# A Trainium2 kernel of two attention layers: split of the maxima, layer norm, one rounding addition and gate times up move from VectorE to GpSimd

## The edit

Four pieces move from VectorE to GpSimd: the split of the maxima (four operations on VectorE, five on GpSimd), the layer norm of the feed-forward input, the addition that opens the rounding of that input, and the product of gate and up. Gate times up is now formed first, beside the tanh, and VectorE's one remaining operation multiplies it by tanh + 1. GpSimd takes the moved pieces in program order between its masks. VectorE waits for the split before it overwrites the maxima.

```diff
@@ -219,6 +219,7 @@
         vg = [w2([TT, HG, 32]) for _ in range(2)]
         mx = w2([2, CT, HG])
         mres = w2([CT, HG])
+        mneg = w2([CT, HG])
         mp = w2([2, CT, 3, HG], BF16)
         mT = w2([2, W], BF16)
         oc = w2([W])
...
-        X_STEPS, H_STEPS = 7, 7
+        X_STEPS, H_STEPS = 5, 6
...
             def take_gu(n, u):
                 act.wait_ge(gu_ready, 4 * n + u + 1)
                 if u == 0 and not (isinstance(n, int) and n == 0):
-                    act.wait_ge(hr_ready, n)
+                    act.wait_ge(hgu_ready, n)
+                    act.wait_ge(tanh_ready, n)
...
-            def fp4_end(y, e, dst, scale):
-
-                nc.gpsimd.tensor_tensor(y, y, e, ALU.subtract).then_inc(pool_chain, 1)
-                return lambda: nc.gpsimd.tensor_tensor(dst, y, scale, ALU.mult)
+            ch.base, ch.n = POOL_LINKS, 0
+
+            def norm_x(n):
+
+                if n > 0:
+                    pool.wait_ge(xr_ready, n)
+                for t in range(FT):
+                    last = nc.gpsimd.tensor_scalar(xf[:, t, :], x_all[:, FT * n + t, :],
+                                                   mean2[:, FT * n + t:FT * n + t + 1],
+                                                   rs2[:, FT * n + t:FT * n + t + 1], ALU.subtract, ALU.mult)
+                last.then_inc(xf_ready, 1)
+
+            def split_m(n, c):
+
+                pool.wait_ge(max_taken, 32 * n + 16 * (c + 1))
+                if n > 0:
+                    pool.wait_ge(m_turned, 2 * n + c - 1)
+                ch.link(nc.gpsimd.tensor_scalar(mneg[:, :, :], mx[:, c, :, :], -1.0, None, ALU.mult))
+                ch.link(nc.gpsimd.tensor_copy(mp[:, c, :, 0, :], mneg[:, :, :]))
+                ch.link(tt(mres[:, :, :], mneg[:, :, :], mp[:, c, :, 0, :], ALU.subtract))
+                ch.link(nc.gpsimd.tensor_copy(mp[:, c, :, 1, :], mres[:, :, :]))
+                tt(mp[:, c, :, 2, :], mres[:, :, :], mp[:, c, :, 1, :], ALU.subtract).then_inc(m_split, 1)
+                pool.wait_ge(m_split, 2 * n + c + 1)
+
+            def gate_times_up(n):
+
+                pool.wait_ge(gu_taken, 4 * (n + 1))
+                if n > 0:
+                    pool.wait_ge(hr_ready, n)
+                tt(hb[:, :, :], gub[:, 0, :, :], gub[:, 1, :, :], ALU.mult).then_inc(hgu_ready, 1)
 
             def end_x(n):
                 pool.wait_ge(xr_ready, n + 1)
-                last = fp4_end(blocks(fy, XB), blocks(fe, XB), xq.rearrange("p i (k e) -> p (i k) e", e=BLK),
-                               fsx[:, :].unsqueeze(2).to_broadcast([P, XB, BLK]))
-                pool.wait_ge(pool_chain, POOL_LINKS + (1 if isinstance(n, int) and n == 0 else 3 * n - 1))
-                if not (isinstance(n, int) and n == 0):
+                y, e = blocks(fy, XB), blocks(fe, XB)
+                ch.link(tt(y, y, e, ALU.add))
+                ch.link(tt(y, y, e, ALU.subtract))
+                if n > 0:
                     pool.wait_ge(xq_turned, n)
-                last().then_inc(xq_ready, 1)
+                tt(xq.rearrange("p i (k e) -> p (i k) e", e=BLK), y,
+                   fsx[:, :].unsqueeze(2).to_broadcast([P, XB, BLK]), ALU.mult).then_inc(xq_ready, 1)
 
             def end_h(n):
                 pool.wait_ge(hr_ready, n + 1)
-
-                before = POOL_LINKS + 3 * n + (1 if isinstance(n, int) and n == NG - 1 else 2)
-                nc.gpsimd.tensor_tensor(blocks(hy, HB), blocks(hy, HB), blocks(he, HB),
-                                        ALU.add).then_inc(pool_chain, 1)
-                pool.wait_ge(pool_chain, before + 1)
-                last = fp4_end(blocks(hy, HB), blocks(he, HB),
-                               hq[:, :, 0:I1].rearrange("p i (k e) -> p i k e", e=BLK),
-                               fsh[:, :].rearrange("p (i k) -> p i k", i=FT).unsqueeze(3)
-                               .to_broadcast([P, FT, HB // FT, BLK]))
-                pool.wait_ge(pool_chain, before + 2)
-                if not (isinstance(n, int) and n == 0):
+                y, e = blocks(hy, HB), blocks(he, HB)
+                ch.link(tt(y, y, e, ALU.add))
+                ch.link(tt(y, y, e, ALU.subtract))
+                if n > 0:
                     pool.wait_ge(h_turned, FT * n)
-                last().then_inc(hq_ready, 1)
+                tt(hq[:, :, 0:I1].rearrange("p i (k e) -> p i k e", e=BLK), y,
+                   fsh[:, :].rearrange("p (i k) -> p i k", i=FT).unsqueeze(3)
+                   .to_broadcast([P, FT, HB // FT, BLK]), ALU.mult).then_inc(hq_ready, 1)
 
             def pool_group(n, par, first, final):
                 for k in range(NS):
@@ -1290,21 +1315,32 @@
                         nc.gpsimd.affine_select(out=pr, in_=pr, pattern=[[0, HG // nm], [1, P]],
                                                 compare_op=ALU.is_ge, fill=0.0, base=0,
                                                 channel_multiplier=-1).then_inc(masked, 1)
+                    if k == 0 and not final:
+                        norm_x(n + 1)
                     if k == 3 and not final:
                         end_x(n + 1)
                         if not (isinstance(n, int) and n < NST - 1):
                             pool.wait_ge(pv_done, NS * (n + 2 - NST))
                         load_v(n + 1, (par + 1) % NST)
+                    if k == 6:
+                        gate_times_up(n)
+                        if not final:
+                            split_m(n + 1, 0)
                     if k == 7:
                         end_h(n)
-
+                if not final:
+                    split_m(n + 1, 1)
+
+            norm_x(0)
             end_x(0)
+            split_m(0, 0)
             pool.wait_ge(parts_out, 1 + 96 * NCH * B)
             fill_stacks((2,), 2)
             nc.gpsimd.memset(vg[2][:, :, :, :], 0.0).then_inc(stacks_set, 1)
             pool.wait_ge(stacks_set, 5)
             nc.gpsimd.memset(vg[2][:, :, :, D:D + 1], 1.0).then_inc(stacks_set, 1)
             pool.wait_ge(stacks_set, 6)
+            split_m(0, 1)
             groups(pool, pool_group)
...
-            def split_m(n, c):
-
-                k = 3 * (2 * n + c)
-                m = mx[:, c, :, :]
-                dve.wait_ge(max_taken, 32 * n + 16 * (c + 1))
-                if not (isinstance(n, int) and n == 0):
-                    dve.wait_ge(m_turned, 2 * n + c - 1)
-                v.tensor_scalar(mp[:, c, :, 0, :], m, -1.0, None, ALU.mult).then_inc(split_chain, 1)
-                dve.wait_ge(split_chain, k + 1)
-                v.scalar_tensor_tensor(mres[:, :, :], m, -1.0, mp[:, c, :, 0, :], ALU.mult,
-                                       ALU.subtract).then_inc(split_chain, 1)
-                dve.wait_ge(split_chain, k + 2)
-                v.tensor_copy(mp[:, c, :, 1, :], mres[:, :, :]).then_inc(split_chain, 1)
-                dve.wait_ge(split_chain, k + 3)
-                v.tensor_tensor(mp[:, c, :, 2, :], mres[:, :, :], mp[:, c, :, 1, :], ALU.subtract).then_inc(m_split, 1)
-
...
             def fp4_x(n, i):
 
-                at = 0 if isinstance(n, int) and n == 0 else FFN_LINKS * (n - 1) + X_STEPS
+                at = 0 if n == 0 else FFN_LINKS * (n - 1) + X_STEPS
                 if i == 0:
-                    if not (isinstance(n, int) and n == 0):
+                    dve.wait_ge(xf_ready, n + 1)
+                    if n > 0:
                         dve.wait_ge(xq_ready, n)
-                    for t in range(FT):
-                        last = v.tensor_scalar(xf[:, t, :],
-                                               x_all[:, bass.ds(FT * n + t, 1), :].rearrange("p o c -> p (o c)"),
-                                               mean2[:, bass.ds(FT * n + t, 1)], rs2[:, bass.ds(FT * n + t, 1)],
-                                               ALU.subtract, ALU.mult)
                 else:
                     dve.wait_ge(ffn_chain, at + i)
-                    last = fp4_step(i - 1, xf.rearrange("p i (k e) -> p (i k) e", e=BLK), XB, fax[:, :], fsx[:, :],
-                                    frx[:, :], blocks(fy, XB), blocks(fe, XB))
+                last = fp4_step(i, xf.rearrange("p i (k e) -> p (i k) e", e=BLK), XB, fax[:, :], fsx[:, :],
+                                frx[:, :], blocks(fy, XB), blocks(fe, XB))
                 last.then_inc(*((xr_ready, 1) if i == X_STEPS else (ffn_chain, 1)))
 
             def fp4_h(n, i, final=False):
@@ -1617,15 +1633,13 @@
                 at = FFN_LINKS * n + (X_STEPS if final else 2 * X_STEPS)
                 if i == 0:
                     dve.wait_ge(tanh_ready, n + 1)
-                    if not (isinstance(n, int) and n == 0):
+                    dve.wait_ge(hgu_ready, n + 1)
+                    if n > 0:
                         dve.wait_ge(hq_ready, n)
-                    last = v.scalar_tensor_tensor(sg[:, :, :], sg[:, :, :], 1.0, gub[:, 0, :, :], ALU.add, ALU.mult)
-                elif i == 1:
-                    dve.wait_ge(ffn_chain, at + i)
```

(13 more changed lines are left out.)

## The computation

```python
xn = layernorm(x)
x = x + attention(xn) + ffn(xn)

# attention: 16 heads of 8 channels, rotary positions, causal
scores = einsum("bthd,bshd->bhts", q, k) / sqrt(8) + causal
out = einsum("bhts,bshd->bthd", softmax(scores), v) @ Wo

# ffn: both operands of each product are rounded in blocks of 16
scale = max(|block|) / 6
rounded = nearest_fp4(block / scale) * scale
gate, up = fp4_linear(xn, w_gate), fp4_linear(xn, w_up)   # 352 columns each
ffn = fp4_linear(silu(gate) * up, w_down)
```

## Where the time went without the edit

| quantity | before |
|---|---|
| median of 3 runs | 967.94 us (967.03 to 970.35) |
| profiled execution, its own time | 967.83 us |
| span of its trace | 966.1 us |
| TensorE matmuls (PE) busy | 783.9 us, 81% |
| VectorE (DVE) busy | 784.9 us, 81% |
| ScalarE (ACT) busy | 488.1 us, 51% |
| GpSimd (POOL) busy | 344.5 us, 36% |
| chain that ended last | PE 57%, DVE 23%, ACT 11%, issue 6%, POOL 2% |

### One profiled run, no edit

One profiled execution on the slowest core, in us unless ns is written; L12 is line 12 of the kernel. 1 busy time (PEld: TensorE's weight loads), 2 busy tenths in 40 slices (PEclk: granted clock), 3 DMA queues, 4 the chain that ended last, 5 costly groups with the idle time before them and its releaser, 6 DMA issues.

```text
span 966.1 us, 14601 instructions
## 1 busy us (share of the span) xinstructions
PE 783.9 (81%) x4971; PEld 397.0 (41%) x4971; DVE 784.9 (81%) x1940; ACT 488.1 (51%) x980; POOL 344.5 (36%) x453
## 2 busy tenths in 40 slices
PE   1658858767754898888988888889888898888897
PEld 0337546455531234344343343433434334334354
DVE  5785896969649888898888988989889888898844
ACT  0333324324211265666665656666566666565663
POOL 5321374453618233323323243233232332324312
PEclk9888979989876599999999999999999999999999
DMA  6000011020132402102022020120210202200002
GB/s 198 29 1 1 1 33 33 1 67 0 34 66 65 67 2 35 20 16 35 1 34 34 2 35 10 26 35 1 36 20 15 34 3 34 34 2 2 2 23 66
DMA packets 26905, 27.80 MB, mean 29 GB/s; under 512 B 3024, under 2 KB 20304, under 8 KB 26704
## 3 DMA queue, kind: packets, MB, share of 16 engines
q1 hardware_dynamic: 26832, 26.87, 13.9%
HBM read 18.08 MB, written 8.39 MB: 27 GB/s over the span
## 4 chain that ended last, share of the span: by engine, by line
PE 57%; DVE 23%; ACT 11%; issue 6%; POOL 2%; ACTq 0%; DVEq 0%; POOLq 0%
PE PC L775 13%; PE PB L750 12%; PE PA L739 9%; DVE PA L1566 7%; ACT area L1124 7%; PE PD L797 5%; PE PA L628 3%; PE PA L620 2%; PE PD L815 2%; DVE area L1464 2%; ACT area L1060 2%; PE PA L582 2%; PE PD L807 2%; DVE area L1432 1%; DVE area L1385 1%
## 5 line engine op out<-in xcount | busy, mean ns | idle before, releaser
L1124 ACT ACTIVATE area<-PB 128x512 f32<-128x512 f32 (+1 forms) x608 | 323.3, 577 | 230.9 <-PE PB L750 229.5
L1566 DVE CUSTOM_DVE_ANT_0 PA<-PA,strip 128x896 f32<-128x896 f32 (+7 forms) x512 | 380.7, 773 | 60.9 <-PE PA L739 60.7
L1290 POOL TENSOR_SCALAR_AFFINE_SELECT area<-area 128x256 f32<-128x256 f32 (+1 forms) x224 | 98.4, 443 | 412.3 <-ACT area L1124 412.3
L739 PE MATMUL PA<-area 96*128 96x512 bf16 (+3 forms) x768 | 202.8, 340 | 37.8 <-DVE area L1566 35.2
L750 PE MATMUL PB<-area 99*128 99x512 bf16 (+3 forms) x768 | 211.0, 332 | 13.0 <-ACT area L1124 9.6
L775 PE MATMUL PC<-area 128*32 128x512 f32 (+3 forms) x1536 | 164.3, 500 | 0.1
L750 PEld LDWEIGHTS PB<-area 99*128 99x128 bf16 x768 | 67.3, 98 | 133.7 <-ACT area L1124 100.7
L739 PEld LDWEIGHTS PA<-area 96*128 96x128 bf16 x768 | 70.2, 99 | 109.3 <-DVE area L1566 65.5
L556 PE MATMUL PC<-ident,area 128*128 128x128 f32 x128 | 22.8, 307 | 71.6 <-DVE area L1464 42.0
L1566 DVE DVE_READ_ACCUMULATOR2_ANT area<- 128x1 f32 x512 | 71.6, 140 | 0.0
L797 PE MATMUL PD<-w_gu,area 128*128 128x176 f32 x256 | 53.7, 332 | 15.0 <-ACT area L1060 14.7
(11 more groups left out here) (145 smaller groups left out, 1122.4 us busy)
## 6 DMA issues: line engine op xcount, KB each, us to landing
qparts<-area SPq DMA_DIRECT2D x24, 128.0 KB, 2.4
kparts<-area SPq DMA_DIRECT2D x24, 128.0 KB, 2.4
area<-qparts SPq DMA_DIRECT2D x16, 192.0 KB
area<-kparts SPq DMA_DIRECT2D x16, 192.0 KB
x_all<-in SPq DMA_DIRECT2D x4, 512.0 KB, 4.2
area<-qparts SPq DMA_DIRECT2D x16, 128.0 KB
area<-kparts SPq DMA_DIRECT2D x16, 128.0 KB
out<-area SPq DMA_DIRECT2D x8, 256.0 KB, 2.3
```

What stands on the lines that cost most here:

```text
L739: last = mm(PA[:, max_bank(u) + s0 // 512, 0:sw], qst[par][0:KA, j, tb * P:(tb + 1) * P], kst[par][0:KA, j, s0:s0 + sw], start=True, stop= ...
L1124: av(probs[:, k % SLOTS, hp * p:hp * (p + 1), off:W], PB[:, (BEFORE[k] + p) % 2, 0:hp * w].rearrange("p (h t) -> p h t", h=hp), ACT.Exp).t ...
L1290: nc.gpsimd.affine_select(out=pr, in_=pr, pattern=[[0, HG // nm], [1, P]], compare_op=ALU.is_ge, fill=0.0, base=0, channel_multiplier=-1). ...
L1566: v.tensor_tensor_reduce(scores, scores, strip[:, T - w:T], 1.0, -3.4e38, ALU.add, ALU.max, mx[:, tb // CT, tb % CT, j:j + 1]).then_inc(ma ...
```

## On the chip

The edit hardly moved the run time (+0.25%).

| quantity | before | after |
|---|---|---|
| median of 20 runs each | 967.49 us (965.22 to 970.35) | 970.32 us (966.34 to 973.85) |
| ratio after to before | | 1.0025, 95% interval 1.0015 to 1.0035 |
| profiled execution, its own time | 967.83 us | 972.66 us |
| span of its trace | 966.1 us | 970.9 us |
| VectorE busy | 784.9 us | 725.5 us |

The change makes the kernel slower by 0.25%. VectorE loses 59 us of work and GpSimd takes on 114 us. The profiled execution of after is 2.3 us over its median, so its trace shows the loss somewhat too large.

What follows compares the result with a forecast made beforehand. The prediction took TensorE to set the loop's pace, VectorE nearly as full, and VectorE to bound the phase ahead. A loss near 8 us less 11 us gained gave 3.5 us faster, 964.5 us, range 955 to 975.

Steps and rivals of the forecast that it cites:

- the late start: Ahead of the loop: first normalisation queued behind GpSimd's fills, first row maximum 9.5 us later, a loss near 8 us.
- The splits that left VectorE: Ahead of the loop: splits taken off VectorE reduce the delay that reaches the loop by about 1.7 us.
- The gain in the loop: In the loop: a lighter VectorE gains 0.75 us per group, over 15 groups 11 us.
- TensorE's 2.2 us of waiting for VectorE: In the group read: score products idle for row maxima, all that a lighter VectorE can give back directly.
- The rival named in the prediction: In the loop: VectorE waits for GpSimd's 1.7 us gate-up product, gain nil, late start remains, 976 us; slower given 0.28.
- TensorE sets the pace: In the loop: TensorE bounds a period near 39 us, with VectorE nearly as full.

## Looking back

### Why the prediction was wrong

**The outcome.** The kernel became slower, 967.49 to 970.32 us, where 964.5 us and faster was forecast. The main cause is the first layer norm of the feed-forward input: on GpSimd it stands behind GpSimd's remaining work of the first block and its fills, and VectorE, TensorE and the loop wait for it. Moved alone, in a kernel otherwise as before, it takes the time from 967.92 to 977.28 us. With it alone put back on VectorE, the rest of the change makes the kernel faster, 964.27 against 967.92 us. So the rest of the change gains 3.65 us by the medians, and the late start costs 970.32 - 964.27 = 6.05 us on top (medians of two series). That leaves 2.4 us slower; the two medians of the series with the kernel after lie 2.8 us apart. In the traces the gain of the rest is 3.5 us: 0.5 us ahead of the loop, 1.5 us in group 0 and 1.5 us in the 14 periods behind it.

**The late start: right, in part by luck.** The prediction had the first row maximum 9.5 us later, near 312 us, and 8 us of loss. The trace has it at 310.99 us instead of 302.73, in an execution whose first block ended 1.25 us earlier (VectorE's last rotary addition starts at 291.66 instead of 292.91 us): 9.5 us later by the same count. Errors cancelled in it. GpSimd took 1.59 us for the normalisation, where 0.9 us had been estimated without a row to rest on; against that, GpSimd's fills ended 0.4 us earlier by the same count, and VectorE's rounding took 1.94 us (309.05 to 310.99 us) and not 2.3 us. The splits that left VectorE, put at 1.7 us, gave back 0.9 us: from the first row maximum to ScalarE's first copy in the loop it is 24.45 us before and 23.54 us after. The loss is 6 us beside the rest of the change, and 9.4 us without it.

**The gain in the loop: this step failed.** The prediction put the gain at 0.75 us per group, over 15 groups 11 us, and took TensorE's 2.2 us of waiting for VectorE in a group for time that a lighter VectorE could give back. VectorE did become lighter, by 3.2 us of busy time in a period (34.43 to 31.23 us) where some 4.3 us had been counted. Measured gain: 0.11 us per group, 39.24 to 39.13 us, or 1.5 us between ScalarE's copies at 348.32 and 897.74 us before (549.42 us) and 354.63 and 902.57 us after (547.94 us). Over 12 periods TensorE waits 18.8 us for VectorE before and 18.9 us after, 1.57 us in each; the 2.2 us came from a stretch that was 0.6 us longer than a period and took in the wait at a group's end twice. The longest such wait is seen in this stretch of the timeline of the kernel before:

```profile
622.58 0.96 DVE L1566 CUSTOM_DVE_ANT_0 PA<-PA,strip 128x768 f32<-128x768 f32 x1 [0.57 <-PE PA L739]
...
623.46 0.25 DVE L1590 RECIPROCAL area<-PD 128x16 f32<-128x16 f32 x1
...
623.75 0.29 DVE L1592 TENSOR_TENSOR o_all<-PD,area 128x128 f32<-128x128 f32 x1
623.96 0.96 DVE L1566 CUSTOM_DVE_ANT_0 PA<-PA,strip 128x768 f32<-128x768 f32 x1
...
625.02 0.50 PE L739 MATMUL PA<-area 96*128 96x512 bf16 x2 [0.82 <-DVE area L1566]
```

TensorE waits 0.82 us at 625.02 us for the row maximum of 623.96 us. But the row maximum that opens this run of VectorE, at 622.58 us, itself had to wait 0.57 us for TensorE's scores. The wait is a round trip: VectorE was already free when the scores came, and whatever is taken off it earlier only makes it free sooner. All that stands between is one row maximum and two operations that stay on VectorE. The same holds at the end of a group:

```profile
602.53 1.23 DVE L1566 CUSTOM_DVE_ANT_0 PA<-PA,strip 128x1024 f32<-128x1024 f32 x1 [0.82 <-PE PA L739]
...
603.97 0.22 PE L739 MATMUL PA<-area 96*128 96x128 bf16 x1 [0.15 <-DVE area L1566]
...
605.06 0.23 PE L739 MATMUL PA<-area 96*128 96x128 bf16 x1 [0.60 <-DVE area L1566]
```

VectorE waits 0.82 us for the scores, and TensorE then 0.15 and 0.60 us for the maxima made of them. These three waits, 0.82, 0.15 and 0.60 us, are the whole 1.57 us of a period. So the time taken off VectorE became idle time: its waits for TensorE grew from 45.6 to 76.8 us.

What little was won is one wait that was no round trip. Behind the split, four operations from 616.96 to 618.41 us, VectorE ran late, and a weight load of TensorE waited for it before; after, the same load does not. On the chain that ended last the two products behind this load take 0.39 us before and 0.27 us after, and these 0.12 us are what the period lost. Timeline of TensorE's weight loads, first before, then after:

```profile
619.27 0.11 PEld L739 LDWEIGHTS PA<-area 96*128 96x128 bf16 x2 [0.28 <-DVE area L1566]
```

```profile
624.75 0.23 PEld L741 LDWEIGHTS PA<-area 96*128 96x128 bf16 x2
```

**The rival named in the prediction: wrong in its reason.** It had the loop gain nothing because VectorE waits for GpSimd's product of gate and up. In the trace of the kernel after GpSimd ends that product at 630.82 us and VectorE takes it up at 630.91 us, 0.34 us after it was free; the layer norm costs VectorE another 0.4 us a group. Neither reaches the period: with the moved work left out of the loop, on VectorE and on GpSimd, but for one short VectorE operation in place of each split, the period was 39.13 us too. That GpSimd is the slower engine for these pieces (0.80 us for a normalisation of 128 columns, 0.34 us on VectorE) does not count in the loop for the same reason.

**"TensorE sets the pace": right in direction, not alone.** With 8 of TensorE's 16 gate and up products left out in each group from the second on, and VectorE's work as before, the period fell to 38.56 us and the time to 957.42 us. TensorE's busy time fell by 1.2 us a group and 0.68 us came back. Its waits for VectorE rose from 18.8 to 24.4 us in the same 470 us, by one new wait of 0.45 us in a period, behind VectorE's split. This one is no round trip: VectorE had not waited for TensorE in the 10 us before it. So a lighter VectorE could count once TensorE has less to do; that was not run.

The Trainium skill, Perfetto Trace Analysis, section Optimization Strategies, says to optimise the engines that block the critical path when the matmul engine sits idle for others. No run here contradicts that, but the trace shows what it needs ahead of it: TensorE did sit idle for VectorE, 18.8 us in 12 periods, the blocking engine was relieved until it waited 31 us longer for TensorE, and TensorE's idle time stayed at 18.9 us.

### What to carry to other kernels

Before counting a wait of one engine for another as time to be won, follow it one step back: if the waited-for engine was itself idle for the first engine just before, the wait is a round trip, and only fewer or shorter operations inside that trip, or another order, shorten it. A group's idle column cannot tell this; the timeline around the wait can, and so can the opposite wait in the table of waits. And when work moves to another engine, look at the first instance separately: what is hidden in the loop's steady state can be exposed ahead of it, in program order behind that engine's setup.

### What the runs showed of the hardware

VectorE ran slowly beside a busy GpSimd, and not in every operation. Ahead of the loop of the kernel before, while GpSimd made differences of key and query parts, VectorE's steps of rounding took (start, duration):

```profile
294.27 2.08 DVE L1605 TENSOR_SCALAR area<-x_all,mean,rs 128x128 f32<-128x128 f32 x2
296.38 0.42 DVE L1328 TENSOR_REDUCE area<-area 128x16 f32<-128x256 f32 x1
...
297.96 1.15 DVE L1334 SCALAR_TENSOR_TENSOR area<-area 128x256 f32<-128x256 f32 x1
```

and after, with GpSimd waiting,

```profile
310.00 0.42 DVE L1370 SCALAR_TENSOR_TENSOR area<-area 128x256 f32<-128x256 f32 x1
```

The two normalisations took 2.08 us against 0.60 us for the same pair in the loop, and the product of two inputs 1.15 against 0.42 us; the reduction took 0.42 us either way. With the layer norm alone moved, in a kernel otherwise as before, that product took 0.43 us. So VectorE's 8.5 us of slowed work ahead of the first maximum held some 3 us at its usual pace, and still ended before GpSimd could have started on it. The Trainium skill, SBUF — State Buffer, section Summary: rules for kernel authors, says that where a VectorE operation is in a two-port mode, or has two SBUF inputs while a GpSimd operation reads SBUF, the second of the two to issue waits until the first has finished; the trace agrees as far as these durations go.

In the kernel before, TensorE's granted clock falls from 1.00, the 2.4 GHz level, to 0.50, the 1.2 GHz level, while it waits 8.36 us for the first row maximum. It stays there until 339 us, though TensorE is busy 2.27 to 3.00 us in each 3 us from 330 us on, and is back at 1.00 from 342 us, within group 0. When it rises differs from kernel to kernel, and group 0 is longer or shorter by it. Windows from ScalarE's copy of the first rounded input, just ahead of its first exponential in the loop, to its first copy of attention output, busy us of PE, PEld, DVE, ACT and POOL, granted clock, DMA share and GB/s: the run with the first layer norm back on VectorE, and the run with the moved work left out.

```profile
326.66:346.31 19.65, 18.72 (x103) 8.66 (x101) 14.02 (x49) 12.34 (x26) 8.52 (x19) 0.75 0.22 28
```

```profile
325.87:342.94 17.07, 15.95 (x103) 7.62 (x101) 14.62 (x51) 12.11 (x26) 5.15 (x11) 0.91 0.23 30
```

At a mean clock of 0.75 the stretch takes 19.65 us, at 0.91 it takes 17.07 us, and the same 103 matrix products keep TensorE busy for 18.72 and 15.95 us; before it is 21.14 us at 0.71, and after 20.10 us at 0.73. These 2.6 us are most of the 3.45 us between those two runs, and the 1.5 us between 21.14 and 19.65 us are part of the 3.65 us that the change without its late start gains. Why the clock rises sooner in one kernel than in another was not tried.
